# A short-format step-size product of 80 rows, and a shorter lower bound, in the gates stage of a Mamba kernel

### What is the reference?

```python
# mamba_branch, run for two directions of the same sequence (2304 tokens, 512 channels)
x = silu(dwconv(x, conv_w, conv_b, (3, 0)))          # depthwise, 4 taps
xd = jnp.einsum('bdl,kd->bkl', x, xproj_w)           # 16 + 16 + 16 rows
dt, Bm, Cm = xd[:, :16], xd[:, 16:32], xd[:, 32:]
delta = softplus(jnp.einsum('brl,dr->bdl', dt, dtproj_w) + dtproj_b)
return selective_scan(x, delta, A, Bm, Cm, D) * silu(z)
```

### Which lines change?

The projection gives 80 rows: the 16 step rows three times, and B and C in between (high, B, low, C, again). VectorE writes them to a tile xs in TensorE's short format (float32r, rounded), and writes to the low rows the remainder. The weights stand in a tile of 80 rows as rounded, zero, rounded, zero, remainder, built once by GpSimd. One short-format product of 80 rows then gives high x high + low x high + high x low. The rows are split twice, once per direction: behind the fourth convolution of VectorE, and inside tile 3. The lower bound e - e*e/2 becomes ((e - 2) * e) * -0.5, so three operations become two.

```diff
-        xd = sb("xd", [ROWS_XD, DIRECTIONS, TOKENS])
+        xd = sb("xd", [ROWS_DT, DIRECTIONS, TOKENS])
+        xs = sb("xs", [ROWS_DT, TOKENS])
...
-        w_dt = sb("w_dt", [RANK, INNER])
+        w_dt = sb("w_dt", [ROWS_DT, INNER])
...
+            for at, n, first in ((0, 2, 0), (2, 1, 0), (3, 1, 2), (4, 1, 0)):
+                sp.dma_start(w_xp[:, :, RANK * at:RANK * (at + n)],
+                             xp[:, :, RANK * first:RANK * (first + n)]).then_inc(weights_in, 16)
...
-                        last = nc.tensor.matmul(banks("dt", 2 * i + hf)[:, c, :], w_dt[:, t * P:(t + 1) * P],
-                                                xd[0:RANK, d, at:at + THIRD], start=True, stop=True)
+                        last = nc.tensor.matmul(banks("dt", 2 * i + hf)[:, c, :], w_dt[:, t * P:(t + 1) * P].bitcast(FP32R),
+                                                xs[:, at:at + THIRD].bitcast(FP32R), start=True, stop=True)
...
-                    if i == DT:
-                        pe.wait_ge(xd_done, DIRECTIONS * NC)
+                    if i % DT == 0:
+                        pe.wait_ge(xs_done, 2 * (i // DT + 1))
                     steps(i)
...
+            def split_rows(d):
+                if d:
+                    dve.wait_ge(dt_mm, 2 * DT)
+                dve.wait_ge(xd_done, (d + 1) * NC)
+                dve.tensor_scalar(xs[:, :].bitcast(FP32R), xd[:, d, :], 1.0, None, ALU.mult).then_inc(xs_done, 1)
+                dve.wait_ge(xs_done, 2 * d + 1)
+                dve.tensor_tensor(xs[LOW_ROWS, :].bitcast(FP32R), xd[LOW_ROWS, d, :], xs[LOW_ROWS, :],
+                                  ALU.subtract).then_inc(xs_done, 1)
             for n, (d, t) in enumerate(DVE_CONVS):
+                if n == SPLIT_BEHIND:
+                    split_rows(0)
...
                 step(dve.tensor_tensor(li, li, other[:, :], ALU.add))
-                step(dve.tensor_scalar(other[:, :], ei, -0.5, 1.0, ALU.mult, ALU.add))
-                step(dve.tensor_tensor(other[:, :], other[:, :], ei, ALU.mult))
-                step(dve.tensor_tensor(li, li, other[:, :], ALU.max))
+                if i == DT - 1:
+                    split_rows(1)
+                step(dve.scalar_tensor_tensor(other[:, :], ei, -2.0, ei, ALU.add, ALU.mult))
+                step(dve.scalar_tensor_tensor(li, other[:, :], -0.5, li, ALU.mult, ALU.max))
```

More of the change, by code:

```diff
@@ L590, in gates_stage @@
         ROWS_XD = RANK + 2 * STATES
+        HIGH_ROWS, B_ROWS, LOW_ROWS, C_ROWS, AGAIN_ROWS = (slice(RANK * n, RANK * (n + 1)) for n in range(5))
+        ROWS_DT = 5 * RANK
         PE_CONVS = [(0, 0), (1, 0), (1, 1)]
@@ L603, in gates_stage @@
         dtap = sb("dtap", [P, PE_TILES, TAPS, P])
-        w_xp = sb("w_xp", [P, DT, ROWS_XD])
-        w_dt = sb("w_dt", [RANK, INNER])
+        w_xp = sb("w_xp", [P, DT, ROWS_DT])
+        w_dt = sb("w_dt", [ROWS_DT, INNER])
         convw = sb("convw", [P, DT, TAPS])
@@ L609, in gates_stage @@
         ps = ctx.enter_context(nc.psum_tensor("s2_ps", [P, 8, BANK], FP32))
+        SPLIT_BEHIND = 4
         TURNS = 6
@@ L617, in gates_stage @@
         turned = xpad[:, 2, 0:TOKENS].rearrange("p (k c) -> p k c", c=P)
+        w_raw = e[0:ROWS_DT, 0, 0:INNER]
         bT = xpad[:, 3, 0:DIRECTIONS * TT * STATES].rearrange("p (d k n) -> p d k n", d=DIRECTIONS, n=STATES)
-        weights_in, conv_in, pad_zero, taps_built = sem("weights_in"), sem("conv_in"), sem("pad_zero"), sem("taps_built")
+        weights_in, conv_in, pad_zero, built = sem("weights_in"), sem("conv_in"), sem("pad_zero"), sem("built")
         u_out, bc_out, bT_out, delta_out = sem("u_out"), sem("bc_out"), sem("bT_out"), [sem("delta_out0"), sem("delta_out1")]
@@ L628, in gates_stage @@
         turn_mm, turn_done, bturn_mm, bturn_done = sem("turn_mm"), sem("turn_done"), sem("bturn_mm"), sem("bturn_done")
+        raw_in, xs_done = sem("raw_in"), sem("xs_done")
         dve_step = sem("dve_step")
@@ L697, in _ @@
                                    (cols[:, 0, :], w["m_conv_bcol"], conv_in), (ident[:, :], w["ident"], conv_in),
-                                   (cols[:, 1, :], w["m_dtproj_bcol"], weights_in),
-                                   (w_xp[:, :, :], w["m_xproj_wT"].rearrange("(a p) e -> p a e", p=P), weights_in),
-                                   (w_dt[:, :], w["m_dtproj_wT"], weights_in)):
+                                   (cols[:, 1, :], w["m_dtproj_bcol"], weights_in)):
                 sp.dma_start(dst, src).then_inc(done, 16)
+            xp = w["m_xproj_wT"].rearrange("(a p) e -> p a e", p=P)
+            for at, n, first in ((0, 2, 0), (2, 1, 0), (3, 1, 2), (4, 1, 0)):
+                sp.dma_start(w_xp[:, :, RANK * at:RANK * (at + n)],
+                             xp[:, :, RANK * first:RANK * (first + n)]).then_inc(weights_in, 16)
+            sp.wait_ge(pad_zero, 3)
+            for rows in (HIGH_ROWS, LOW_ROWS, AGAIN_ROWS):
+                sp.dma_start(w_raw[rows, :], w["m_dtproj_wT"]).then_inc(raw_in, 16)
             def store_u(d, t):
@@ L708, in store_rows @@
                 sp.wait_ge(xd_done, (d + 1) * NC)
-                sp.dma_start(bc_dram[d].rearrange("j k n -> (j k) n"), xd[RANK:RANK + 2 * STATES, d, :]).then_inc(bc_out, 16)
+                for j, rows in enumerate((B_ROWS, C_ROWS)):
+                    sp.dma_start(bc_dram[d, j], xd[rows, d, :]).then_inc(bc_out, 16)
             def store_turned(i):
@@ L736, in _ @@
             sp.wait_ge(u_out, 16 * DIRECTIONS * DT)
-            sp.wait_ge(bc_out, 16 * DIRECTIONS)
+            sp.wait_ge(bc_out, 16 * 2 * DIRECTIONS)
             sp.wait_ge(bT_out, 16)
@@ L774, in turn_rows @@
                         last = nc.tensor.transpose(ps[:, side_bank("b", n), k * ROWS_XD:(k + 1) * ROWS_XD],
-                                                   xd[:, d, at:at + P], ident[0:ROWS_XD, 0:ROWS_XD])
+                                                   xd[0:ROWS_XD, d, at:at + P], ident[0:ROWS_XD, 0:ROWS_XD])
                     last.then_inc(bturn_mm, 1)
@@ L783, in steps @@
                         at = hf * HALF + c * THIRD
-                        last = nc.tensor.matmul(banks("dt", 2 * i + hf)[:, c, :], w_dt[:, t * P:(t + 1) * P],
-                                                xd[0:RANK, d, at:at + THIRD], start=True, stop=True)
+                        last = nc.tensor.matmul(banks("dt", 2 * i + hf)[:, c, :], w_dt[:, t * P:(t + 1) * P].bitcast(FP32R),
+                                                xs[:, at:at + THIRD].bitcast(FP32R), start=True, stop=True)
                     last.then_inc(dt_mm, 1)
             pe.wait_ge(conv_in, 16 * 3)
-            pe.wait_ge(pad_zero, 2)
-            pe.wait_ge(taps_built, 1)
+            pe.wait_ge(pad_zero, 3)
+            pe.wait_ge(built, 1)
             convolve(0)
-            pe.wait_ge(weights_in, 16 * 3)
+            pe.wait_ge(weights_in, 16 * 5)
             pe.wait_ge(silu_done, 2)
@@ L796, in _ @@
                 for c, (c0, cn) in enumerate(CHUNKS):
-                    last = nc.tensor.matmul(ps[0:ROWS_XD, 2 + c, 0:cn], w_xp[:, a, :], u[:, 0, a, c0:c0 + cn],
+                    last = nc.tensor.matmul(ps[0:ROWS_DT, 2 + c, 0:cn], w_xp[:, a, :], u[:, 0, a, c0:c0 + cn],
                                             start=(j == 0), stop=(j == DT - 1))
@@ L801, in _ @@
             pe.wait_ge(xd_done, NC)
-            pe.wait_ge(taps_built, PE_TILES)
+            pe.wait_ge(built, PE_TILES + 3)
             for i in range(TILES + 1):
                 if i < TILES:
-                    if i == DT:
-                        pe.wait_ge(xd_done, DIRECTIONS * NC)
+                    if i % DT == 0:
+                        pe.wait_ge(xs_done, 2 * (i // DT + 1))
                     steps(i)
@@ L816, in _ @@
                     for a in range(DT):
-                        last = nc.tensor.matmul(ps[0:ROWS_XD, side_bank("xd", c), 0:cn], w_xp[:, a, :],
+                        last = nc.tensor.matmul(ps[0:ROWS_DT, side_bank("xd", c), 0:cn], w_xp[:, a, :],
                                                 u[:, 1, a, c0:c0 + cn], start=(a == 0), stop=(a == DT - 1))
@@ L845, in rows @@
                 act.wait_ge(xd_mm, d * NC + c + 1)
-                act.activation(xd[:, d, c0:c0 + cn], ps[0:ROWS_XD, side_bank("xd", c) if d else 2 + c, 0:cn],
+                act.activation(xd[:, d, c0:c0 + cn], ps[0:ROWS_DT, side_bank("xd", c) if d else 2 + c, 0:cn],
                                ACT.Copy).then_inc(xd_done, 1)
@@ L869, in _ @@
             act.wait_ge(conv_in, 16 * 3)
-            act.wait_ge(pad_zero, 2)
+            act.wait_ge(pad_zero, 3)
             for d, t in DVE_CONVS:
@@ L878, in _ @@
                 rows(0, c)
-            act.wait_ge(weights_in, 16 * 3)
+            act.wait_ge(weights_in, 16 * 5)
+            act.wait_ge(built, PE_TILES + 3)
             for i in range(TILES + 1):
@@ L917, in _ @@
         def _(pool):
+            pool.memset(w_raw, 0.0).then_inc(pad_zero, 1)
             pool.wait_ge(conv_in, 16 * 3)
```

(13 more changed lines are left out.)

### Where does the old version spend its time?

The page is one execution under the profiler, slowest core; times in us unless marked ns, Lnnn a source line. Parts: engine busy times, 40 slices in busy tenths (PEclk is TensorE's granted clock), DMA queues, the critical chain, the costliest instruction groups (busy, mean ns, idle before and its releaser), DMA issues. The chain is left out here.

```text
span 2243.0 us, 74574 instructions; the slowest of 8 cores (2216.6 to 2243.0 us)
## 1 busy us (share of the span) xinstructions
PE 1905.5 (85%) x33504; PEld 1427.9 (64%) x33504; DVE 1764.2 (79%) x1712; ACT 1590.2 (71%) x2167; POOL 720.9 (32%) x413
## 2 busy tenths in 40 slices
PE   7799898654989899998999682888888898869998
PEld 4689744334777777777777571455555455549998
DVE  6877287886999999899999475887777777756765
ACT  5865366665998989887867055999999999952222
POOL 0000000003999999999999212000000000000000
PEclk8789998556999999999999896999999999988999
DMA  3000123335443534455553414000000100012220
GB/s 113 1 15 29 47 119 132 110 106 156 120 128 99 127 99 116 127 138 128 143 133 91 166 36 139 27 28 27 27 28 27 28 27 27 28 47 81 76 96 29
DMA packets 112495, 180.63 MB, mean 81 GB/s; under 512 B 16712, under 2 KB 76120, under 8 KB 109808
## 3 DMA queue, kind: packets, MB, share of 16 engines
q1 hardware_dynamic: 112176, 175.86, 26.6%
HBM read 121.98 MB, written 52.96 MB: 78 GB/s over the span
## 5 line engine op out<-in xcount | busy, mean ns | idle before, releaser
L1364 POOL TENSOR_TENSOR s_hc<-s_h,s_crep 128x768 f32<-128x768 f32 x384 | 688.9, 1830 | 18.9 <-DVE s_h L1395 18.3
L2009 ACT ACTIVATE s_probs<-s_ps 128x1536 f32<-128x1536 f32 (+1 forms) x448 | 581.7, 1414 | 35.0 <-PE s_ps L2125 28.1
L1395 DVE TENSOR_TENSOR_SCAN s_h<-s_decay,s_carry,s_ps 128x768 f32<-128x768 f32 x256 | 442.1, 1793 | 22.5 <-PE s_ps L1226 20.3
L1226 PE MATMUL s_ps<-s_diag,s_duT 128*32 128x128 f32 x13824 | 412.7, 276 | 48.2 <-issue 29.7
L1226 PEld LDWEIGHTS s_ps<-s_diag,s_duT 128*32 128x32 f32 x13824 | 394.1, 111 | 80.8 <-issue 72.6
L1337 ACT ACTIVATE s_decay<-s_delta,s_rates 128x768 f32<-128x768 f32 x384 | 357.1, 931 | 91.4 <-DVE s_h L1395 81.1
L2160 PE MATMUL s_ps<-s_probs,vaug 128*6 128x288 f32 (+8 forms) x7168 | 350.4, 324 | 3.8 <-DVE s_y L2080 3.0
L2117 PE MATMUL s_ps<-s_q,s_k 21*128 21x288 bf16 (+8 forms) x3584 | 196.4, 241 | 51.0 <-ACT s_probs L2009 43.9
L2160 PEld LDWEIGHTS s_ps<-s_probs,vaug 128*6 128x6 f32 (+1 forms) x7168 | 151.8, 87 | 123.9 <-issue 7.1
L1395 DVE TENSOR_TENSOR_SCAN s_h<-s_decay,s_ps 128x768 f32<-128x768 f32 x128 | 214.4, 1735 | 18.9 <-PE s_ps L1226 15.7
L2066 DVE SCALAR_TENSOR_TENSOR s_apart<-s_apart,s_power 128x1408 f32<-128x1408 f32 x128 | 207.4, 1620 | 2.2
(11 more groups left out here) (248 smaller groups left out, 2945.1 us busy)
## 6 DMA issues: line engine op xcount, KB each, us to landing
s_delta<-delta SPq DMA_DIRECT2D x92, 384.0 KB, 4.6
expert_raw<-in_W_dram SPq DMA_DIRECT2D x16, 1024.0 KB, 7.3
s_k<-kparts SPq DMA_DIRECT2D x128, 81.0 KB
u<-s_u SPq DMA_DIRECT2D x8, 1152.0 KB, 4.4
delta<-s_big SPq DMA_DIRECT2D x8, 1152.0 KB, 4.3
duT<-xpad SPq DMA_DIRECT2D x16, 576.0 KB, 3.6
s_duT<-duT SPq DMA_DIRECT2D x24, 384.0 KB, 4.0
s_crep<-bc SPq DMA_DIRECT2D x96, 96.0 KB, 2.9
```

Of the source, the lines that this page charges most:

```text
L1226: last = nc.tensor.matmul(drive(n)[STRIP * s:STRIP * (s + 1), k * P:(k + 1) * P], duT[:, q % 3, k, STRIP * g:STRIP * (g + 1)], diag[:, dia ...
L1364: pool.tensor_tensor(hc[:, n % RING, :], h[:, n % RING, :], crep[:, m, :], ALU.mult).then_inc(weighted, 1)
L1395: dve.tensor_tensor_scan(h[:, n % RING, :], decay[:, n % DECAYS, :], drive(n), before, ALU.mult, ALU.add).then_inc(scanned, 1)
L2009: act.activation(probs[:, n % PROBS, 0:size, :], ps[:, at:at + size, :], ACT.Exp, scale=HEAD_DIM ** -0.5).then_inc(probs_done, 1)
```

### How fast was the old version?

| what | value |
|---|---|
| median of 3 runs (lowest to highest) | 2245.06 us (2241.97 to 2309.79) |
| the profiled execution | 2244.93 us; span of its slowest core 2243.0 us |
| spans of the 8 cores | 2216.6 to 2243.0 us |
| gates stage, first operation to last copy | 273.3 to 521.8 us |
| busy from 423 to 446 us (one tile, 23 us) | PE 12.60, DVE 20.50, ACT 15.31 us; granted clock 0.50 |
| busy from 375 to 401 us (one tile, 26 us) | PE 23.52, DVE 20.62, ACT 16.59 us; granted clock 0.83 |
| VectorE at the end of its convolutions | idle 6.91 us until the first exponential, at 325.06 us |

### Faster or slower?

Change in run time: -0.54%.

| what | before | after |
|---|---|---|
| median of 20 runs each | 2242.59 us | 2230.3 us |
| ratio, 95% interval | | 0.9946 (0.9924 to 0.9968) |
| profiled execution; span of its slowest core | 2244.93; 2243.0 us | 2224.84; 2222.6 us |
| gates stage, mean of 8 cores (249.1 to 259.1; 237.5 to 242.3) | 254.3 us | 240.4 us |
| start of the stage, mean of 8 cores | 267.1 us | 269.5 us |

A forecast was written before the change was run, and what follows sets the result against it. Two loops of nearly the same length, VectorE's and ScalarE's behind the step products, were taken to set the pace. Waits saved 14 us, VectorE's operations 10.5, the second split cost 4: net 20.5, giving 2225 us, range 2214 to 2237.

The forecast's parts named there:

- Two loops of nearly the same length: Gates stage: VectorE's 20.7 us per tile and ScalarE's loop of some 22 us, which loses about 5 and drops below VectorE's.
- the waits of tiles 4 to 7: VectorE's waits for the exponential in the late tiles should vanish, about 7 us.
- the waits before tiles 1 to 3: VectorE's waits in the early tiles shrink from 17 to about 10 us.
- the shorter chain over all 8 tiles: VectorE loses one operation of 1.36 us per tile; two fused ones cost 2.62 us each: 10.5 us saved.
- second split: The split that lies on VectorE's path was to cost 4 us.
- What holds the waits that are left: Tiles 1 to 3: convolutions and the projection of direction 1 still stand between, leaving about 10 us of waits.
- The first split given back and hidden: Delays the first steps by 4 us, returned by their faster products; fits VectorE's 6.9 us idle before tile 0.
- way to slower: TensorE at half clock already at tile 1: convolutions (15 us) and direction-1 projections (13 us) double, kernel about 2253 us.
- a lower clock on the projection between tiles 2 and 3: With TensorE less busy, this may take 1 or 2 us of the net gain.

### Why was the prediction right in direction and range, and where its sum was off?

**The main cause.** The kernel became 0.54% faster (ratio 0.9946, 0.9924 to 0.9968) because the gates stage shrank from 254.3 to 240.4 us (mean of 8 cores), and the stage shrank because ScalarE no longer waits for the step products: the six products of a tile take 1.3 to 2.6 us in place of 4.6 to 8.0 on the profiled core, and ScalarE's wait for them fell from 33.7 to 3.6 us over the last six tiles. When the short-format products were issued four times over, with all else of the change in place, the stage took 260.6 us. The shorter bound is worth 6.1 us on top of the new product (246.5 to 240.4) and only 0.8 us without it (254.3 to 253.4): in the kernel before, on the profiled core, the loop over ScalarE's copies, TensorE's steps and ScalarE's exponential took 21.9 us or more per tile, and VectorE's 20.8 fitted inside it. With the shorter bound alone VectorE's waits before the last seven tiles grew by 9.9 us (mean of 8 cores), as much as seven shorter chains save (9.8). The Trainium skill, in Perfetto Trace Analysis, Identifying the Most-Contended Engine, advises to optimize the engine with the highest occupancy first. Here that was VectorE (20.6 of 21.9 us in a late tile of the kernel before, ScalarE 14.2, TensorE 12.0). Read as an advice to take work off that engine, it is not borne out here, and the measurement decides: less work for VectorE alone gave 0.8 us, the shorter product on TensorE, with its splits, 7.8.

**Two loops of nearly the same length, right.** The prediction said that ScalarE's loop would fall below VectorE's and that the waits of tiles 4 to 7 would vanish. They did: in the kernel after, VectorE goes through them without a gap, one tile every 19.42 us, on all eight cores. But the prediction read one core. There the late waits were 7.3 us together; on three of the eight cores they were 0 to 1.3 us, so the mean gain was 5.1 us. The granted clock goes with it: where it was 0.50 through tiles 4 to 7, the float32 product took 8.04 us each time and ScalarE's loop was the longer; on a core where it was 0.86 over one such product, that took 4.68 us and VectorE had no wait. The Trainium skill, in FP8 and Floating Point Precision, TensorE Precision Notes, says that true float32 takes four passes through the array. The trace agrees: six float32 products took 8.04 us and twenty-four short-format ones 8.05, both at a clock of 0.50 and of 384 columns each.

**The bound's saving counted twice, wrong.** The prediction let the waits before tiles 1 to 3 shrink from 17 to about 10 us, and beside that added 10.5 us for the shorter chain over all 8 tiles. With the new product and the old bound those waits are 9.3 us on the profiled core and 10.0 as a mean of eight, so the first figure was right for the product alone. With the new bound they are 14.0 and 14.1: the next exponential is late in tiles 0 to 2 whatever VectorE does, so the 4.1 us that it saves there (three times 1.4) become wait. The two terms overlap: the shorter chain counts in 5 tiles, not in 8. On the profiled core the four terms were -11.3 (chain), -10.3 (waits), +3.9 (second split) and +2.7 us (later tile 0), together -15.0, where the prediction had -10.5, -14, +4 and 0, together -20.5. The stage lost 13.9 us as a mean of eight cores, less than on this one, because of the three cores with few late waits. The fused operations took 2.56 us each, not the 2.62 taken from the convolutions, which is why the chain gave 0.8 us more than forecast.

**What holds the waits that are left, right.** The prediction put them behind convolutions and the projection of direction 1. With one tap in place of four in TensorE's convolutions of direction 1 (three taps left out), the waits before tiles 1 and 2, 2.9 and 6.8 us, were gone and the stage took 229.5 us. The third, 4.2 us, stayed at 3.8 to 5.1 us on seven cores. It stands behind the third piece of the projection, for which ScalarE waits 5.66 us: on the eighth core of that run this piece took 3.63 us in place of 5.7 to 6.3, and the wait before tile 3 was 1.59 us. That is a chance of one core and not an experiment, but the piece and the wait are shorter by about the same, 2.1 and 2.2 us against the nearest core.

**The first split given back and hidden, wrong in part.** The prediction said that the first split's 4 us would be returned by the faster first products and that its VectorE time would fit VectorE's idle time. Idle time of VectorE was not the question: TensorE needs the split's output before the first steps. With both splits taken away (ScalarE writing the rounded rows, the remainder left out) the stage took 231.8 us, so the two splits cost 8.6 us. From the end of the first projection to tile 0 it was 12.6 us in the kernel before, 9.6 with the short product and no split, and 14.1 with the split (means of 8 cores): the faster product gave back 3.0 us, the split cost 4.5, and 1.5 stayed. The split costs more than its two operations (3.9 us) because TensorE stands idle 4.70 us for it and then runs the first product at a clock of 0.50, in 2.26 in place of 1.30 us. In all, tile 0 began 2.0 us later than before; the last half microsecond lies ahead of the projection's end and is no more than the scatter there.

**The second split, right.** It was put at 4 us on VectorE's path; the two operations take 1.36 and 2.55 us, and without them the way from tile 0 to the last tile is 3.5 us shorter.

**The clock.** The prediction's way to slower, half clock from tile 1 on with convolutions and projections doubled, did not come: over TensorE's second convolution of direction 1 the granted clock was 0.85, and that convolution took 18.43 us against 17.36 at 0.91 in the kernel before (17.2 to 18.8 us on its eight cores; the prediction reckoned with 15). The deep fall comes in both kernels only with tile 3, when the convolutions are over (0.62 from 401 to 424 us after, 0.61 from 405 to 428 us before; 0.50 is 1.2 of 2.4 GHz). Behind it the clock is 0.59 to 0.68 after, and the new product is so short that this no longer reaches VectorE. But the clock was not free. The prediction said that a lower clock on the projection between tiles 2 and 3 may take 1 or 2 us, and left this out of its sum. It took 2.4 us: the third piece of the projection, after 4.74 us in which TensorE stood idle, ran at 0.60 and took 5.96 us, against 3.60 at 1.00 before, and ScalarE waited for it. The 80 output rows in place of 48 are not the reason: at 1.00 such a piece of 80 rows took 3.63 us. This is why the wait before tile 3 fell only from 4.93 to 4.20 us although ScalarE's waits for the product of tile 3 fell by 4.4: the slower piece and the shorter chain, 2.4 and 1.4 us, took 3.8 of it back. It was the same on the other cores (5.9 to 6.1 us at 0.59 to 0.61; before, 3.6 at 1.00 on the seven where the piece stands apart). The first two pieces ran faster, 7.03 against 9.13 us, and won nothing, since they were done before ScalarE came to copy them. What is gone with the long product is the spread of the cores: the stage took 249.1 to 259.1 us before, with the clock of its late tiles, and 237.5 to 242.3 us after.

### What carries over to other kernels?

Where one engine is busy 90% and still waits a little in every period, another loop sets the pace: 1.4 us taken from the busy engine eight times gave 0.8 us until that loop was shortened, and 6.1 us afterwards. A saving in work and a saving in waits must not be added for the same period; take the maximum of the two loops tile by tile. Where the two are as near as here, read more than one core: which loop was the longer went with the granted clock, and differed from core to core. A shorter piece on TensorE can make the next one longer: here a piece that others wait for took 5.96 in place of 3.60 us after a longer idle time. Before calling a new operation hidden in an engine's idle time, ask who reads its output: here the reader was on the path, and 3.9 us of "idle time" work cost 4.5 us on the way to the first tile.

### What did the runs show of the hardware that was not expected?

VectorE's convolution operations of 2304 columns take 2.62 us, but in the kernel after two of the fifteen took longer on every core, while GpSimd built the step weights: 2.85 and 3.51 us on core 6, 2.85 and 3.62 on core 3, 1.1 us together. When ScalarE rounded the weights in their place (0.61 us, the remainder left out), all fifteen took 2.62 again. The Trainium skill, in SBUF — State Buffer, "SBUF: two separate sides", states that a VectorE operation with two SBUF inputs and a GpSimd operation that reads SBUF hold a shared port pair exclusively, so that the later one blocks. The trace agrees for the longer of the two: it began 1.1 us before GpSimd's subtraction ended and took 0.9 us more than the others. It agrees less well for the other, which began 1.3 us before the end of GpSimd's rounding and took only 0.2 us more. GpSimd's rounding of 80 x 512 took 2.2 to 3.5 us on the eight cores, which suggests that it was held up too; its subtraction of 16 x 512 took 2.5 us on all. GpSimd's spans in the profile are rough, so these overlaps are, too.
